# Turning the softmax shifts of quads 1 to 3 with one transpose and two small transfers

## The chip, the cores and the metric

The program runs on all 8 cores of one Trainium2 chip. Its time is the device time of the slowest core in microseconds. Cores 0 to 3 are one die, cores 4 to 7 the other.

## The reference, cut to what matters

Two decoder blocks follow each other. The first is an attention with one head and a mixture of low-rank experts; the change does not touch it. The second attends with 16 heads of 32 columns over 2048 keys, with a mask, and then a low-rank feed-forward layer:

```python
q = _split_heads(query @ Wq + bq)          # 16 heads of depth 32
k = _split_heads(key @ Wk + bk)
v = _split_heads(value @ Wv + bv)
logits = jnp.einsum('bhqd,bhkd->bhqk', q, k) * scale
logits = logits + mask.astype(logits.dtype) * NEG
attn = jax.nn.softmax(logits, axis=-1)
out = jnp.einsum('bhqk,bhkd->bhqd', attn, v)
```

A softmax in this form needs, for each query and head, the maximum over the 2048 keys before anything is exponentiated. That maximum, negated, is the "shift".

## The kernel before, in words

Each core owns 256 queries (`OWN`, two tiles of 128, `QT` = 2) of one batch. The second attention is `second_stage`. The 16 heads are worked in 4 quads (`QUADS`) of 4 heads (`HPQ`). Every quad is gone through twice.

In the first pass a tile (`score_tile`, L1083) is 128 queries by 512 keys of one head, a matmul of 512 columns into one of three PSUM banks (`FIRST`); VectorE takes the row maximum of it (L1217). A quad has 4 x 2 x 4 = 32 such tiles. In the second pass a step `g` (64 in all, 16 for each quad) is 128 keys by 256 queries for the 4 heads: four matmuls of 256 columns (`second`, L1277) into the two-bank buffers `SECOND`, one exponential of 1024 columns on ScalarE (L1138), and then the products with the values (`values`, L1289). GpSimd adds the exponentials of two steps (L1114), and TensorE sums each such pair with a matmul against ones (`sum_pair`, L1296).

The shift reaches the scores through the matmul itself: the operand `q_aug[u]` of a quad has 100 rows, 96 for the three-part product of queries and keys, rows 96 and 97 (`K_SHIFT` to `K_MASK`) for the shift in two parts, and 2 for the mask. `shift_of(u)` on VectorE (L1161 to L1167) makes the 16 columns of the tile `shift` (4 heads by 2 query tiles by 2 parts), with queries along the partitions. They must be turned, so that queries lie along the free dimension, and they must land in partitions 96 and 97. Before the change `turn_shift` does it with a slice of 98 columns for each of the 8 pairs of columns, so that the pair ends in partitions 96 and 97: eight transposes (L1247) in two banks, and two copies of 2 x 512 by VectorE (`move_shift`, L1172). Quad 0 has the second copy on ScalarE (L1131).

The order of TensorE is written out by hand. A period `p` (32 of them, 8 for each quad) is `second(2p)`, the first-pass work in place 0, `second(2p+1)`, that in place 1, `visit(p-1)` (the values of two steps and the sum of a pair), and that in place 2. `first_pass_order` puts the tiles of quad u+1 beside the steps of quad u. Tiles of quads 2 and 3 end in place 2 of period 5 of the quad before, those of quad 1 in place 1. The turn stands at the head of place 0 of period 7 (`TURN_PERIOD` = `QP - 1`), one period before the first step of the next quad. The waits of `first` (L1250) include the loads of the queries and keys (`query_ready`, `head_ready`) ahead of every tile.

SyncE loads the keys of later heads (`load_head`, L1058) in order; the load of heads 10 to 13 waits until the 16 steps of quad 0 have been issued through TensorE, that of heads 14 and 15 until the 32 of quads 0 and 1. The weights of the last stage follow.

Of the kernel before, what the change touches and what calls it, by code (L numbers as in the profile page):

```python
# [8 lines left out]
F32 = mybir.dt.float32  # L9
F32R = mybir.dt.float32r  # L10
I32 = mybir.dt.int32
ALU = mybir.AluOpType
ACT = mybir.ActivationFunctionType
# [3 lines left out]
P = 128  # L17
# [3 lines left out]
QT = OWN // P  # L21
# [4 lines left out]
KT = SK // P  # L26
# [6 lines left out]
HPQ = P // HD  # L33
# [10 lines left out]
K_SHIFT = 3 * HD  # L44
K_MASK = K_SHIFT + 2
# [99 lines left out]
STEPS = QUADS * KT  # L145
HEAD_SLOTS = 10
FIRST_TILES = HPQ * QT * NCH
NM = HPQ * QT
# [8 lines left out]
def cols(c):  # L157
    return slice(c * P, (c + 1) * P)
# [16 lines left out]
def memory(nc, ctx):  # L175
# [6 lines left out]
    m = Shared()  # L182

    def sb(name, shape, dt=F32):
        return ctx.enter_context(nc.sbuf_tensor(name, shape, dt))
# [20 lines left out]
    m.early_max, m.part_max, m.row_max = sb("early_max", [P, NM, 2]), sb("part_max", [P, NM, NCH]), sb("row_max", [P, NM])  # L206
    m.shift_hi = sb("shift_hi", [P, NM], F32R)
    m.shift = sb("shift", [P, K_SHIFT + 2 * NM])
    m.inverse = sb("inverse", [P, OWN])

    base = (nc.sbuf_base + 31) // 32 * 32
# [71 lines left out]
def first_stage(nc, d, s, sh, m, sem):  # L283
# [511 lines left out]
    def tensor(pe):  # L795
# [65 lines left out]
        for step in ORDER:  # L861
# [104 lines left out]
            elif kind == "query1":  # L966
# [10 lines left out]
PERIODS, QP = STEPS // 2, KT // 2  # L977
# [6 lines left out]
QUAD1_SLOTS = {p: (2, 2, 1) for p in range(6)}  # L984
LATER_SLOTS = {-2: (0, 1, 1), -1: (1, 1, 1), 0: (1, 1, 1), 1: (1, 2, 1), 2: (2, 2, 1), 3: (2, 2, 1), 4: (2, 2, 1),
               5: (2, 2, 1)}
TURN_PERIOD = QP - 1


def first_pass_order():  # L990

    beside = [[[], [], []] for _ in range(PERIODS)]
    before = []
    for u in range(1, QUADS):
        start = (u - 1) * QP
        tiles = [("tile", u, h, t, n) for h in range(HPQ) for t in range(QT) for n in range(NCH)]
        slots = QUAD1_SLOTS if u == 1 else LATER_SLOTS
        places = [(start + p, place) for p, counts in slots.items() for place, n in enumerate(counts) for _ in range(n)]  # L1000
        if u == 1:
            before, tiles = tiles[:LED], tiles[LED:]
        assert len(places) >= len(tiles)
        for tile, (p, place) in zip(tiles, places):
            beside[p][place].append(tile)
        at = beside[start + TURN_PERIOD][0]
        at[0:0] = [("turn", u, 0), ("turn", u, 1)]
    return before, beside


def second_stage(nc, d, s, sh, m, sem):

    ps = sh.ps
    FIRST, SECOND, BOTH, LAST_SUM = (0, 1, 4), (2, 5), 7, 4
    k_aug, q_aug, v_sb, probs, pair_sum, o_all = m.k_aug, m.q_aug, m.v_sb, m.exps, m.pair_sum, m.o_all
    part_max, row_max, shift_hi, shift = m.part_max, m.row_max, m.shift_hi, m.shift
    ones, ident, inverse, both = m.ones, m.ident, m.inverse, m.bo0

    head_loaded = [sem(f"head_loaded{i}") for i in range(HEAD_SLOTS)]
    q_loaded, q_rows_loaded = [sem(f"q_loaded{i}") for i in range(H)], [sem(f"q_rows_loaded{i}") for i in range(QUADS)]  # L1020
    turn0_done = sem("turn0_done")
    first_done, first_read = sem("first_done"), sem("first_read")
    shift_step, shift_moved = sem("shift_step"), sem("shift_moved")
    second_done, exp_done, values_done = sem("second_done"), sem("exp_done"), sem("values_done")
# [5 lines left out]
    before, beside = first_pass_order()  # L1030
    first_order = before + [x for period in beside for place in period for x in place]
    first_at = {x: i for i, x in enumerate(first_order)}
    sh.first_count = len(first_order)
    SHIFT_STEPS = 4

    def pair_ready(j):

        return (pair_added, j + 1) if j < POOL_PAIRS else (pair_by_dve, j - POOL_PAIRS + 1)
# [34 lines left out]
    def query_ready(pe, u, h):  # L1073
        pe.wait_ge(q_rows_loaded[u], 16)
        pe.wait_ge(q_loaded[u * HPQ + h], 48)

    def head_ready(pe, u, h):
        head = u * HPQ + h
        pe.wait_ge(head_loaded[head % HEAD_SLOTS], 32 + 48 * (head // HEAD_SLOTS + 1))

    def score_tile(out, u, h, t, n):

        return nc.tensor.matmul(out, q_aug[u][:, h, cols(t)],  # L1083
                                k_aug[(u * HPQ + h) % HEAD_SLOTS][:, n * 512:(n + 1) * 512], start=True, stop=True)

    def shift_rows(u, half, bank):

        return (q_aug[u][K_SHIFT:K_MASK, 2 * half:2 * half + 2, :],
                ps[K_SHIFT:K_MASK, bank, :].rearrange("l (h q) -> l h q", h=2))

    sh.load_head, sh.load_q, sh.head_ready, sh.score_tile = load_head, load_q, head_ready, score_tile
    sh.load_q_rows, sh.query_ready = load_q_rows, query_ready
# [29 lines left out]
    def scalar(act):  # L1122
        def move_both(u):
            act.wait_ge(values_done, (u + 1) * KT)
            act.wait_ge(sums_done, (u + 1) * QP)
            if u > 0:
                act.wait_ge(o_scaled, u)
            nc.scalar.activation(both[:, :], ps[:, BOTH, :], ACT.Copy).then_inc(both_moved, 1)

        act.wait_ge(turn0_done, 2)  # L1130
        nc.scalar.activation(*shift_rows(0, 1, SECOND[0] + 1), ACT.Copy).then_inc(shift_moved, 1)  # L1131
        for g in range(STEPS):
            act.wait_ge(second_done, g + 1)
            if g >= P_SLOTS:
                act.wait_ge(values_done, g - P_SLOTS + 1)
                act.wait_ge(*pair_ready((g - P_SLOTS) // 2))
            at = SECOND[g % 2]
            nc.scalar.activation(probs[g % P_SLOTS][:, :, :].rearrange("p (a b) q -> p a (b q)", a=2),  # L1138
                                 ps[:, at:at + 2, :], ACT.Exp).then_inc(exp_done, 1)
            if g % 2 == 1 and g >= KT:  # L1140
                u, at = g // KT - 1, g % KT // 2
                if at == MOVE_AT:
                    move_both(u)
                elif at == BIAS_AT:
                    act.wait_ge(o_scaled, u + 1)
                    nc.scalar.activation(o_all[:, u, :], o_all[:, u, :], ACT.Identity, bias=m.bv1[:, u:u + 1]
                                         ).then_inc(o_biased, 1)

    def vector(dve):
        v = nc.vector  # L1150
# [17 lines left out]
                                   in1=shift_hi[:, :].bitcast(F32), op0=ALU.mult, op1=ALU.subtract  # L1168
                                   ).then_inc(shift_step, 1)

        def move_shift(u, half, bank):
            return v.tensor_copy(*shift_rows(u, half, bank))  # L1172

        def add_pairs(j):

# [33 lines left out]
        def first(x):  # L1209
            i = first_at[x]  # L1210
            dve.wait_ge(first_done, i + 1)
            bank = FIRST[i % len(FIRST)]
            if x[0] == "turn":
                move_shift(x[1], x[2], bank).then_inc(first_read, 1)
                return
            _, u, h, t, n = x
            v.tensor_reduce(part_max[:, h * QT + t, n:n + 1], ps[:, bank, :], AX_X, ALU.max).then_inc(first_read, 1)  # L1217
            if (h, t, n) == (HPQ - 1, QT - 1, NCH - 1):
                shift_of(u)

        shift_of(0)
        dve.wait_ge(turn0_done, 1)
        move_shift(0, 0, SECOND[0]).then_inc(shift_moved, 1)
        for x in before:
            first(x)
        for p in range(PERIODS):
# [12 lines left out]
    def tensor(pe):  # L1239
        mm = nc.tensor.matmul  # L1240

        def turn_shift(u, half, bank):

            pe.wait_ge(shift_step, (u + 1) * SHIFT_STEPS)
            for i in range(2 * QT):
                at = 2 * (half * 2 * QT + i)
                last = nc.tensor.transpose(ps[0:K_MASK, bank, cols(i)], shift[:, at:at + K_MASK], ident[:, :])  # L1247
            return last

        def first(x):  # L1250
            i = first_at[x]
            bank = FIRST[i % len(FIRST)]
            if i >= len(FIRST):
                pe.wait_ge(first_read, i - len(FIRST) + 1)
            else:
                pe.wait_ge(sh.dve_done, DVE_AT[("early", EARLY - 1)])
                pe.wait_ge(sh.act_done, ACT_AT[("v", NCH - 1, CT - 1)])
            if x[0] == "turn":
                last = turn_shift(x[1], x[2], bank)
            else:  # L1260
                _, u, h, t, n = x
                query_ready(pe, u, h)
                head_ready(pe, u, h)
                last = score_tile(ps[:, bank, :], u, h, t, n)
            last.then_inc(first_done, 1)

        def second(g):
            u, kt = divmod(g, KT)
            if kt == 0 and u > 0:
                pe.wait_ge(first_read, first_at[("turn", u, 1)] + 1)  # L1270
            if g >= 2:
                pe.wait_ge(exp_done, g - 1)
            else:
                pe.wait_ge(shift_moved, 2)
                pe.wait_ge(sh.act_done, ACT_AT[("v", NCH - 1, CT - 1)])
            for h in range(HPQ):
                last = mm(ps[:, SECOND[g % 2] + h // 2, h % 2 * OWN:(h % 2 + 1) * OWN],  # L1277
                          k_aug[(u * HPQ + h) % HEAD_SLOTS][:, cols(kt)], q_aug[u][:, h, :], start=True, stop=True)
            last.then_inc(second_done, 1)
# [48 lines left out]
            values(STEPS - 1)  # L1328

        for half in range(2):  # L1330
            turn_shift(0, half, SECOND[0] + half).then_inc(turn0_done, 1)
        for x in before:
            first(x)
        for p in range(PERIODS):
# [10 lines left out]
        last_visit()  # L1345

    return sync, gpsimd, scalar, vector, tensor


# [169 lines left out]
def build(nc, d, out):  # L1519
# [4 lines left out]
    with ExitStack() as ctx:  # L1524
        def sem(name):
            return ctx.enter_context(nc.semaphore(name))

        m = memory(nc, ctx)

        sh = Shared()  # L1530
# [73 lines left out]
```

## Time and profile before

| what | value |
|---|---|
| median of three runs | 344.18 us |
| the three runs | 343.83, 344.18, 347.47 us |
| the profiled execution | 347.5 us |
| its span on the slowest core (core 4) | 345.8 us |
| spans of the eight cores | 340.5 to 345.8 us |
| TensorE busy on core 4 | 327.8 us |

The profile is one execution, followed on its slowest core. Its span is 1.7 us shorter than the time of that execution, the rest lying around the first and last instruction. The second attention stage runs from about 203 us to 312 us of the span. Times on its clock are "us from the span's start". A line such as L1277 is a line of the kernel before.

### The profile page before, as it was taken

The numbers are of one execution on the slowest core, as the hardware profiler recorded it, in microseconds if no ns is written. First come the engines' busy times: TensorE is split into PE (matmuls) and PEld (weight loads), VectorE is DVE, ScalarE is ACT, GpSimd is POOL, SyncE is SP. The second block draws the span as 40 slices with busy tenths as digits, with TensorE's granted clock in tenths as the row PEclk, the third lists the DMA queues.
The fourth block names the chain that finished last, engine by engine and source line by source line (L and its number), as shares of the span: only waits on it lengthen the run. The fifth ranks groups of instructions, "written<-read, shape, count | busy, mean of one in ns | idle before, by whom it ended". The sixth has DMA issues, their size and how long they took to land.

```text
span 345.8 us, 6346 instructions; the slowest of 8 cores (340.5 to 345.8 us)
## 1 busy us (share of the span) xinstructions
PE 327.8 (95%) x2401; PEld 258.4 (75%) x2401; DVE 223.1 (65%) x383; ACT 150.3 (43%) x235; POOL 115.4 (33%) x94
## 2 busy tenths in 40 slices
PE   1999997999999889999999999999999999999896
PEld 1888986898899878677888866666666666564695
DVE  5483742988737762723648888887886984785411
ACT  1374313314827351051321144565555565982363
POOL 5030300600670062480400007657756757300400
PEclk9999999999999999999999999999999999999999
DMA  6999999499699359640635117109604990000001
GB/s 162 307 309 300 138 194 276 146 173 203 173 165 204 120 116 224 175 93 0 140 89 130 51 50 168 36 2 230 138 0 121 293 216 14 0 2 2 2 16 46
DMA packets 23214, 45.18 MB, mean 131 GB/s; under 512 B 4618, under 2 KB 7690, under 8 KB 21500
## 3 DMA queue, kind: packets, MB, share of 16 engines
q1 hardware_dynamic: 22892, 44.76, 54.0%
q8 instruction: 20, 0.33, 0.4%
q10 hardware_dynamic: 292, 0.01, 0.1%
q14 instruction: 10, 0.08, 0.1%
HBM read 34.03 MB, written 8.93 MB: 124 GB/s over the span
## 4 chain that ended last, share of the span: by engine, by line
PE 74%; DMA 15%; DVE 5%; ACT 3%; SPq 1%; POOL 1%; issue 1%; DVEq 0%; ACTq 0%
PE ps L164 15%; PE ps L898 13%; PE ps L1083 9%; PE ps L1289 9%; PE ps L1277 8%; PE ps L858 6%; DMA scratch_k<-k_part 5%; DMA stage<-in_ctxT 5%; DMA stage<-in_wv 5%; PE ps L1296 4%; DVE part_max L1217 3%; PE ps L1491 2%; PE ps L1485 2%; PE ps L1455 2%; PE ps L932 2%; ACT ctxT L512 1%
## 5 line engine op out<-in xcount | busy, mean ns | idle before, releaser
L1138 ACT ACTIVATE exps<-ps 128x1024 f32<-128x1024 f32 x64 | 62.9, 1024 | 40.6 <-PE ps L1277 40.6
L1114 POOL TENSOR_TENSOR pair_sum<-exps,exps 128x1024 f32<-128x1024 f32 x24 | 57.2, 2385 | 66.8 <-ACT exps L1138 66.8
L1217 DVE TENSOR_REDUCE part_max<-ps 128x1 f32<-128x512 f32 x96 | 61.3, 681 | 13.7 <-PE ps L1083 13.4
L898 PE MATMUL ps<-w_kv,ctxT 128*128 128x512 f32 x192 | 48.6, 397 | 2.4 <-POOL w_kv L482 2.4
L1083 PE MATMUL ps<-k_aug,q_aug 100*128 100x512 f32 x128 | 48.1, 429 | 0.8 <-DVE part_max L1217 0.7
L164 PE MATMUL ps<-ctxT,w_kv 128*128 128x512 f32 x192 | 45.0, 391 | 0.2 <-POOL ctxT L482 0.2
L898 PEld LDWEIGHTS ps<-w_kv,ctxT 128*128 128x128 f32 x192 | 35.8, 188 | 11.1 <-DVE oT L761 2.6
L1277 PEld LDWEIGHTS ps<-q_aug,k_aug 100*128 100x128 f32 x256 | 36.9, 188 | 6.8 <-issue 2.1
L164 PEld LDWEIGHTS ps<-ctxT,w_kv 128*128 128x128 f32 x192 | 35.6, 188 | 7.7 <-issue 0.4
L1277 PE MATMUL ps<-q_aug,k_aug 100*128 100x256 f32 x256 | 40.5, 286 | 0.0
L1289 PE MATMUL ps<-exps,v_sb 128*32 128x256 f32 x512 | 34.4, 385 | 0.0
L1083 PEld LDWEIGHTS ps<-k_aug,q_aug 100*128 100x128 f32 x128 | 23.0, 188 | 14.9 <-DVE part_max L1217 10.9
L569 ACT ACTIVATE v_sb<-ps 128x512 f32<-128x512 f32 x16 | 9.6, 598 | 48.5 <-PE ps L898 48.5
L164 PE MATMUL ps<-folded,ctxT 128*128 128x258 f32 x192 | 23.8, 283 | 2.1 <-DVE k_part L718 2.1
L566 ACT ACTIVATE k_part<-ps,bk 128x512 fp32r<-128x512 f32 x16 | 10.9, 687 | 34.1 <-PE ps L164 20.9
L164 PEld LDWEIGHTS ps<-folded,ctxT 128*128 128x128 f32 x192 | 23.5, 189 | 2.5 <-DVE k_part L718 2.3
L718 DVE SCALAR_TENSOR_TENSOR k_part<-ps,bk,k_part 128x512 fp32r<-128x512 f32 x16 | 11.7, 739 | 19.1 <-ACT k_part L566 17.9
L766 DVE TENSOR_REDUCE early_max<-ps 128x1 f32<-128x1024 f32 x16 | 19.5, 1224 | 5.2 <-PE ps L1083 5.2
L1289 PEld LDWEIGHTS ps<-exps,v_sb 128*32 128x32 f32 x512 | 13.5, 109 | 12.4 <-issue 5.4
L932 PE MATMUL ps<-exps_high,ctx_high 128*128 128x258 f32 x64 | 18.3, 285 | 0.0
L932 PE MATMUL ps<-exps_high,ctx_low 128*128 128x258 f32 x64 | 18.1, 282 | 0.0
L932 PE MATMUL ps<-exps_low,ctx_high 128*128 128x258 f32 x64 | 18.0, 282 | 0.0
(194 smaller groups left out, 495.7 us busy)
## 6 DMA issues: line engine op xcount, KB each, us to landing
k_aug<-scratch_k SPq DMA_DIRECT2D x48, 256.0 KB
scratch_k<-k_part SPq DMA_DIRECT2D x32, 256.0 KB, 10.1
stage<-in_ctxT SPq DMA_DIRECT2D x4, 1024.0 KB, 17.7
stage<-in_ctx SPq DMA_DIRECT2D x4, 1024.0 KB, 10.7
q_aug<-q_part SPq DMA_DIRECT2D x48, 32.0 KB, 1.9
w_q_v<-in_wq0T SPq DMA_DIRECT2D x4, 256.0 KB, 7.2
w_k<-in_wk SPq DMA_DIRECT2D x1, 1024.0 KB, 11.0
stage<-in_wk SPq DMA_DIRECT2D x1, 1024.0 KB, 14.3
```

Source lines behind the costliest of these rows:

```text
L164: last = nc.tensor.matmul(out, w, x, start=(k == 0), stop=(k == len(pairs) - 1))
L766: v.tensor_reduce(m.early_max[:, i // 2, i % 2:i % 2 + 1], ps[:, at:at + 2, :].rearrange("p n k -> p (n k)"), AX_X, ALU.max).then_inc(dve_ ...
L858: last = mm(out, w, x, start=(k == 0), stop=(k == len(pairs) - 1))
L898: last = mm(out, w, x, start=(j == 0), stop=(j == len(pairs) - 1))
L932: last = mm(ps[:, c, 0:NT], rows[a][:, k, cols(c)], exps[b][:, k, :], start=(n + k + i == 0), stop=(n == NCH - 1 and k == CT - 1 and i == ...
L1083: return nc.tensor.matmul(out, q_aug[u][:, h, cols(t)], k_aug[(u * HPQ + h) % HEAD_SLOTS][:, n * 512:(n + 1) * 512], start=True, stop=True)
L1114: nc.gpsimd.tensor_tensor(pair_sum[j % 2][:, :, :], probs[2 * j % P_SLOTS][:, :, :], probs[(2 * j + 1) % P_SLOTS][:, :, :], ALU.add).then_ ...
L1138: nc.scalar.activation(probs[g % P_SLOTS][:, :, :].rearrange("p (a b) q -> p a (b q)", a=2), ps[:, at:at + 2, :], ACT.Exp).then_inc(exp_do ...
L1217: v.tensor_reduce(part_max[:, h * QT + t, n:n + 1], ps[:, bank, :], AX_X, ALU.max).then_inc(first_read, 1)
L1277: last = mm(ps[:, SECOND[g % 2] + h // 2, h % 2 * OWN:(h % 2 + 1) * OWN], k_aug[(u * HPQ + h) % HEAD_SLOTS][:, cols(kt)], q_aug[u][:, h, : ...
L1289: last = mm(ps[h * HD:(h + 1) * HD, BOTH, 0:OWN], v_sb[kt // CT][:, kt % CT, (u * HPQ + h) * HD:(u * HPQ + h + 1) * HD], probs[g % P_SLOTS ...
L1296: last = mm(ps[h * HD:(h + 1) * HD, bank, at:at + OWN], ones[:, 0:HD], exps[:, h, :], start=begin, stop=end, skip_group_check=True)
```

## The change

The shifts of quad 0 are turned as before. For quads 1 to 3 one transpose takes all 16 columns into 16 partitions of a bank, one copy of 16 x 128 by VectorE brings them to a new tile `shift_rows`, and two transfers issued from ScalarE's queue gather them into rows 96 and 97 of `q_aug[u]`: one takes the even rows (8 x 128 values, 4 KB), one the odd. The turn stands one period earlier, in place 1 of period 6 of the quad before. The two transfers are issued behind the exponential of step 14 of a quad. The first step of the next quad waits for both to land, where it had waited for VectorE's copy. Ahead of tiles the waits for queries and keys stand only before the first tile of each head.

```diff
+    m.shift_rows = sb("shift_rows", [2 * NM, P], F32R)
...
-TURN_PERIOD = QP - 1
+TURN_PERIOD, SEND_STEP = QP - 2, KT - 2
+SHIFT_ROWS = 2 * HPQ * QT
...
-        at = beside[start + TURN_PERIOD][0]
-        at[0:0] = [("turn", u, 0), ("turn", u, 1)]
+        beside[start + TURN_PERIOD][1].append(("turn", u))
...
+    def send_shift(act, u):
+
+        act.wait_ge(first_read, first_at[("turn", u)] + 1)
+        for part in range(2):
+            act.dma_start(q_aug[u][K_SHIFT + part:K_SHIFT + part + 1, :, :].rearrange("l h (t q) -> l (h t) q", t=QT).bitcast(F32),
+                          m.shift_rows[part:2 * NM:2, :].bitcast(F32)).then_inc(shift_sent, 16)
...
+            if g % KT == SEND_STEP and g + KT < STEPS:
+                send_shift(act, g // KT + 1)
...
+        def move_shift(u, bank):
+
+            if u > 1:
+                dve.wait_ge(shift_sent, 32 * (u - 1))
+            return v.tensor_copy(m.shift_rows[:, :], ps[0:SHIFT_ROWS, bank, 0:P])
...
+        def turn_shift(u, bank):
+
+            pe.wait_ge(shift_step, (u + 1) * SHIFT_STEPS)
+            return nc.tensor.transpose(ps[0:SHIFT_ROWS, bank, 0:P], shift[:, K_SHIFT:K_SHIFT + SHIFT_ROWS], ident[:, :])
...
-                query_ready(pe, u, h)
-                head_ready(pe, u, h)
+                if (t, n) == (0, 0):
+                    query_ready(pe, u, h)
+                    head_ready(pe, u, h)
...
             if kt == 0 and u > 0:
-                pe.wait_ge(first_read, first_at[("turn", u, 1)] + 1)
+                pe.wait_ge(shift_sent, 32 * u)
```

## Rows read from the trace of the kernel before

**Rows 1.** The page: span, and the chain that ended last, by engine.
```profile
span 345.8 us, 6346 instructions; the slowest of 8 cores (340.5 to 345.8 us)
PE 74%; DMA 15%; DVE 5%; ACT 3%; SPq 1%; POOL 1%; issue 1%; DVEq 0%; ACTq 0%
```

**Rows 2.** The chain of waits: start us, us, what. First turn, then third, with surroundings.
```profile
227.14 1.15 PE ps L1277 x8
228.29 0.23 PE ps L1083
...
230.38 0.47 PE ps L1277 x4
230.85 0.88 PE ps L1247 x8
231.73 0.24 PE ps L1083
...
234.54 0.47 PE ps L1277 x4
...
290.07 0.88 PE ps L1247 x8
290.94 0.47 PE ps L1277 x4
...
295.00 0.63 PE ps L1296 x8
```

**Rows 3.** Timeline of VectorE: start us, us, engine, line, operation, tiles; shifts of quads 0 to 3.
```profile
202.62 0.16 DVE L1167 SCALAR_TENSOR_TENSOR shift<-row_max,shift_hi 128x8 f32<-128x8 f32 x1
227.21 1.47 DVE L1164 TENSOR_SCALAR shift_hi<-row_max 128x8 fp32r<-128x8 f32 x1
228.79 0.16 DVE L1167 SCALAR_TENSOR_TENSOR shift<-row_max,shift_hi 128x8 f32<-128x8 f32 x1
231.33 1.31 DVE L1172 CAST q_aug<-ps 2x512 fp32r<-2x512 f32 x2 [0.21 <-PE ps L1247]
258.48 0.16 DVE L1167 SCALAR_TENSOR_TENSOR shift<-row_max,shift_hi 128x8 f32<-128x8 f32 x1
288.30 0.16 DVE L1167 SCALAR_TENSOR_TENSOR shift<-row_max,shift_hi 128x8 f32<-128x8 f32 x1
```

**Rows 4.** Timeline of TensorE, its weight loads (PEld) and matmuls (PE), same columns.
```profile
202.83 0.88 PEld L1247 LDWEIGHTS ps<-ident,shift 128*98 128x98 f32 x8 [0.17 <-DVE shift L1167]
202.93 1.04 PE L1247 MATMUL ps<-ident,shift 128*98 128x128 f32 x8
228.13 0.39 PE L1083 MATMUL ps<-k_aug,q_aug 100*128 100x512 f32 x1
257.99 0.40 PE L1083 MATMUL ps<-k_aug,q_aug 100*128 100x512 f32 x1
287.90 1.07 PE L1289 MATMUL ps<-exps,v_sb 128*32 128x256 f32 x16
234.15 0.54 PEld L1277 LDWEIGHTS ps<-q_aug,k_aug 100*128 100x128 f32 x3
292.78 0.54 PEld L1277 LDWEIGHTS ps<-q_aug,k_aug 100*128 100x128 f32 x4 [0.41 <-issue]
```

**Rows 5.** Timeline of ScalarE, then of GpSimd, same columns.
```profile
227.85 1.94 ACT L1138 ACTIVATE exps<-ps 128x1024 f32<-128x1024 f32 x2 [1.66 <-PE ps L1277]
230.89 1.02 ACT L1138 ACTIVATE exps<-ps 128x1024 f32<-128x1024 f32 x1 [1.09 <-PE ps L1277]
226.27 2.38 POOL L1114 TENSOR_TENSOR pair_sum<-exps,exps 128x1024 f32<-128x1024 f32 x1 [1.45 <-ACT exps L1138]
229.87 2.38 POOL L1114 TENSOR_TENSOR pair_sum<-exps,exps 128x1024 f32<-128x1024 f32 x1 [1.22 <-ACT exps L1138]
```

**Rows 6.** ScalarE's queue issue of 2 KB, SBUF loads q_aug<-q_part of 32 KB, time to landing.
```profile
L498 ACTq DMA_DIRECT2D bk<-in_bk x1: 443/443/443, 1.8 to 1.8; - x1
...
DMA to landing us min/median/max: 1.8/1.9/4.5
```

**Rows 7.** Timeline of SyncE's issues, and a window: PE, PEld, DVE, ACT, POOL, clock, DMA share, GB/s.
```profile
232.48 5.64 SPq L1058 DMA_DIRECT2D k_aug<-scratch_k  x12
234.00:236.00 2.00, 2.00 (x19) 1.62 (x19) 1.40 (x3) 0.95 (x2) 1.98 (x1) 1.00 0.98 238
```

**Rows 8.** Line L1083 in the stage: what ended its idle time (us, times).
```profile
  DVE part_max L1217: 11.6, 34
```

More of the change, by code:

```diff
@@ L1020, in second_stage @@
     q_loaded, q_rows_loaded = [sem(f"q_loaded{i}") for i in range(H)], [sem(f"q_rows_loaded{i}") for i in range(QUADS)]
-    turn0_done = sem("turn0_done")
+    turn0_done, shift_sent = sem("turn0_done"), sem("shift_sent")
     first_done, first_read = sem("first_done"), sem("first_read")
@@ L1084, in score_tile, with shift_rows @@
                                 k_aug[(u * HPQ + h) % HEAD_SLOTS][:, n * 512:(n + 1) * 512], start=True, stop=True)
-    def shift_rows(u, half, bank):
-        return (q_aug[u][K_SHIFT:K_MASK, 2 * half:2 * half + 2, :],
+    def shift_rows(half, bank):
+        return (q_aug[0][K_SHIFT:K_MASK, 2 * half:2 * half + 2, :],
                 ps[K_SHIFT:K_MASK, bank, :].rearrange("l (h q) -> l h q", h=2))
+    def send_shift(act, u):
[3 more added lines that the diff above has]
+                          m.shift_rows[part:2 * NM:2, :].bitcast(F32)).then_inc(shift_sent, 16)
     sh.load_head, sh.load_q, sh.head_ready, sh.score_tile = load_head, load_q, head_ready, score_tile
@@ L1130, in scalar @@
         act.wait_ge(turn0_done, 2)
-        nc.scalar.activation(*shift_rows(0, 1, SECOND[0] + 1), ACT.Copy).then_inc(shift_moved, 1)
+        nc.scalar.activation(*shift_rows(1, SECOND[0] + 1), ACT.Copy).then_inc(shift_moved, 1)
         for g in range(STEPS):
@@ L1169, in shift_of @@
                                    ).then_inc(shift_step, 1)
-        def move_shift(u, half, bank):
-            return v.tensor_copy(*shift_rows(u, half, bank))
+        def move_shift(u, bank):
+            if u > 1:
+                dve.wait_ge(shift_sent, 32 * (u - 1))
+            return v.tensor_copy(m.shift_rows[:, :], ps[0:SHIFT_ROWS, bank, 0:P])
         def add_pairs(j):
@@ L1213, in first @@
             if x[0] == "turn":
-                move_shift(x[1], x[2], bank).then_inc(first_read, 1)
+                move_shift(x[1], bank).then_inc(first_read, 1)
                 return
@@ L1222, in vector @@
         dve.wait_ge(turn0_done, 1)
-        move_shift(0, 0, SECOND[0]).then_inc(shift_moved, 1)
+        v.tensor_copy(*shift_rows(0, SECOND[0])).then_inc(shift_moved, 1)
         for x in before:
@@ L1240, in tensor, with turn_first_shift @@
         mm = nc.tensor.matmul
-        def turn_shift(u, half, bank):
-            pe.wait_ge(shift_step, (u + 1) * SHIFT_STEPS)
+        def turn_first_shift(half, bank):
+            pe.wait_ge(shift_step, SHIFT_STEPS)
             for i in range(2 * QT):
@@ L1258, in first @@
             if x[0] == "turn":
-                last = turn_shift(x[1], x[2], bank)
+                last = turn_shift(x[1], bank)
             else:
                 _, u, h, t, n = x
-                query_ready(pe, u, h)
-                head_ready(pe, u, h)
+                if (t, n) == (0, 0):
+                    query_ready(pe, u, h)
+                    head_ready(pe, u, h)
                 last = score_tile(ps[:, bank, :], u, h, t, n)
@@ L1330, in tensor @@
         for half in range(2):
-            turn_shift(0, half, SECOND[0] + half).then_inc(turn0_done, 1)
+            turn_first_shift(half, SECOND[0] + half).then_inc(turn0_done, 1)
         for x in before:
```

## The prediction

> **What bounds the kernel now.** I read the page first, then the chain of waits over the second attention stage, then the timelines around the three turns, engine by engine, and last the transfers. The page shows that the chain that ended last is 74% TensorE [rows 1], and within the stage the chain is an almost unbroken run of TensorE work: steps, tiles, values and sums follow each other, and the turns stand in it at 0.88 us each for eight transposes, 0.11 us apiece [rows 2]. There are three such turns in the part that changes (230.85, 260.72 and 290.07 us, all of 0.88 us; the first and last are shown). So whatever TensorE saves or loses there moves the end one for one. One stretch of some 5 us in the period after each of the first two boundaries is bounded by VectorE, but its start waits for a tile of TensorE, so it moves along and absorbs nothing. The profiled execution took 347.5 us, 3.3 us above the median of 344.18; all sums below are differences in it, and I add them to the median.
>
> **Removed.** Three turns of 0.88 us leave the chain: -2.64 us. VectorE loses two copies of together 1.31 us for each quad [rows 3] and gets one of 128 columns instead of twice 512; by the row per column that is about 0.2 us (between 0.16, the shortest VectorE row shown, and 0.66, one old copy). Old copies ran while GpSimd was busy from 229.87 us and were not held [rows 3, 5], so this one should not be either. VectorE had waited for TensorE in these periods, so this is worth nothing by itself.
>
> **Added at the new place: a wait for the shifts.** The turn now stands right behind the two steps of period 6. There the shifts are not ready. Step by step, for quad 1: VectorE's last shift instruction ends at 228.79 + 0.16 = 228.95 us [rows 3]. It is that late because the instruction ahead, `shift_hi`, took 1.47 us, where GpSimd's addition ended at 226.27 + 2.38 = 228.65 [rows 3, 5]. Quad 0 shows what follows: from the end at 202.78 to the weight load at 202.83 it took 0.05 us, and 0.10 us more to the first transpose at 202.93 [rows 3, 4]. With 0.11 us for the transpose the next tile could start at 228.95 + 0.05 + 0.10 + 0.11 = 229.21, where it started at 228.13 [rows 4]: 1.08 us lost. Quad 2: 258.64 + 0.26 = 258.90 against 257.99: 0.91 us. Quad 3, where the values come next: 288.46 + 0.26 = 288.72 against 287.90: 0.82 us. Together 2.81 us. One period later this same delay was covered by a values visit and a tile, which is why the old place paid nothing for it. Queued behind the waiting transpose are the next tile, the values of two steps and a pair sum; ScalarE has its two exponentials to do meanwhile and GpSimd its addition, so nobody else is late first. Removal and wait nearly cancel: -2.64 + 2.81 = +0.17 us. Bounds for the transpose: nothing, or 0.27 us (202.93 to the end of eight at 203.97 is 1.04, less seven starts of 0.11), so +-0.5 us over three.
>
> **Added: two transfers ahead of the next quad.** Count from T, the end of step 14 of the quad (230.85 for the first boundary). The exponential of step 14 starts 0.04 us after it and takes 1.02 [rows 2, 5]. Each issue takes some 0.44 us of ScalarE's queue and an SBUF to SBUF load lands 1.9 us from its issue [rows 6] (1.8 to 4.5). TensorE, without the turn, wants the operand at the weight load of the next quad's first step: 234.15 - 231.73 = T + 2.42 at the first two boundaries, but 292.78 - 290.94 = T + 1.84 at the third, where no tiles lie between [rows 2, 4].
> Everything hangs on when ScalarE's queue issues. If it issues while the exponential runs, the second transfer starts at T + 0.04 + 0.44 and lands at T + 2.38: no wait at the first two boundaries, 0.55 us at the third. If it waits for the end of the exponential, it lands at T + 1.06 + 0.44 + 1.9 = T + 3.40: waits of 1.0, 1.0 and 1.6 us. No row has a transfer issued behind an instruction of ScalarE. The nearest is that two exponentials take 1.94 us, less than twice 1.02 [rows 5]: the second, which has semaphores of its own to pass, begins before the first has ended, so the queue had gone past its waits by then. I take the early issue. The Trainium skill, PSUM — Partial Sum Buffer, section "Engine vs sequencer instructions", says the same of sequencer work: "the sequencer only waits for prior instructions to be *dispatched* to the engine, not to complete"; by it the sum is that of the early issue, and no row here shows a transfer doing so.
> Behind the issues ScalarE has the exponential of step 15. Early, the two issues end at about T + 0.9, before the first exponential does (T + 1.06), and cost nothing. Late, they push it by 0.9 us, which is under TensorE's own wait. GpSimd's addition for the pair then ends about 2.4 us after that exponential; at the third boundary TensorE had waited 0.2 us for it at 295.00 (0.63 against 0.43 us) [rows 2], which a wait of 0.55 us takes over: -0.2 us.
>
> **The waits ahead of tiles.** 84 tiles lose their waits for queries and keys. After a visit the weight load idles 0.41 us before a step [rows 4], and as long before a tile, although a tile has more waits: I take 0. The bound is a gain of 0.05 us (the release time above) for each of the 34 loads that VectorE held [rows 8], 1.7 us; below nothing there is no reason for a loss.
>
> **Sum:** +0.17 + 0.55 - 0.2 + 0 = +0.5 us, so 344.18 + 0.5 = 344.7 us. This is "same": I use 1% (3.4 us) as about what a measurement of this kernel can tell from no change.
>
> **Rivals.**
> *Late issue.* ScalarE's queue triggers only when the exponential is done. For it: no row shows the contrary for a transfer. Against it: the overlap of exponentials. Price: waits of 1.0 + 1.0 + 1.6 = 3.6, less 0.2, plus 0.17: +3.6, 347.8 us. Worse, SyncE now issues its 12 key loads (3 MB) from the end of step 15, about T + 0.7, before the small transfers; at 238 GB/s a load of 256 KB is 1.1 us [rows 7], and one in front at each of two boundaries gives +5.8, 350.0 us. I price the rival at 348.9. It decides once the second transfer lands more than 1.2 us late of TensorE at each boundary. The Trainium skill, DMA: Bandwidth & Descriptors, section "Queues, rings and completion order", has each engine go round its queues a packet at a time, which bounds the delay by what one such packet holds; no run here shows it.
> *Crowding in spite of early issue.* The loads of SyncE and the small ones meet anyway and land as late as the slowest q_aug load, 4.5 us [rows 6] instead of 1.9: 2 x 2.56 us more (T + 4.98 - T - 2.42), 349.8 us. Against it: SyncE's issue comes 0.2 us or more after the second small one.
> *A gain.* The waits ahead of tiles do cost: -1.7 us and 343.0 us. A gain over 1% would need more than the removed turns and this together without any wait for shifts, -4.3 us; the timelines put the shifts later than the step in all three quads, so I leave it little.
>
> **Chances.** Forecast 0.60, late issue 0.20, crowding 0.07, gain 0.13. The first and the last are within 1%, but for 0.03 of unseen gain; the late issue and crowding are slower by over 1%, except for a fifth of the late issue just under it. So faster 0.03, same 0.73, slower 0.24. The range holds forecast and gain and the lower part of the late issue: 342.8 to 348.9 us, about 8 in 10. The likeliest case alone: 343.7 to 346.0.
>
> **What the profile after will show.** One transpose for each of quads 1 to 3, its weight load idle 0.6 to 1.0 us for VectorE's shift (L1167 of before) where I say the gain goes. ScalarE's queue rows for the two transfers inside the exponential's time if the early issue holds, behind it if not. The weight load of the first step of quads 1 and 2 without a wait for a transfer, that of quad 3 waiting about 0.5 us. A copy of 16 x 128 of about 0.2 us. I am wrong if the transfers take over 2.3 us to land, if ScalarE's issues hold the next exponential, or if the transpose does not wait.

## The result

The changed kernel takes 354.62 us (median of four runs, 352.64 to 358.79) where the kernel before takes 344.24 us; the ratio is 1.0247 with a 95% interval of 1.0188 to 1.0305. It is slower by some 8 to 10 us, above my range of 342.8 to 348.9 and far from 344.7.

The page of the changed kernel, span and the chain that ended last, answers to [rows 1].

```profile
span 353.5 us, 6140 instructions; the slowest of 8 cores (347.1 to 353.5 us)
PE 71%; DMA 15%; DVE 7%; ACT 3%; issue 1%; POOL 1%; SPq 1%; ACTq 0%; DVEq 0%
```

Three lines of the table of cores (span, and mean granted clock of TensorE, that is the share of its full speed that the chip lets it run at):

```profile
core 2: 353.5 us, clock 0.986
core 3: 347.1 us, clock 0.998
core 4: 348.1 us, clock 0.994
```

TensorE's share of the chain fell from 74 to 71%, and the cores no longer have the same granted clock: in the kernel before all had 0.998 or 1.000. So there are two things to find, one in the chain and one in the clock.

Core 3 is the undisturbed one. Its timeline around the first turn answers to [rows 3], [rows 4] and [rows 5] (start us, us, engine, line, operation, tiles):

```profile
225.14 0.16 DVE L1177 SCALAR_TENSOR_TENSOR shift<-row_max,shift_hi 128x8 f32<-128x8 f32 x1
225.44 0.27 PE L1266 MATMUL ps<-ident,shift 128*16 128x128 f32 x1 [0.80 <-DVE shift L1177]
225.75 0.28 DVE L1185 CAST shift_rows<-ps 16x128 fp32r<-16x128 f32 x1 [0.45 <-PE ps L1266]
228.51 1.02 ACT L1146 ACTIVATE exps<-ps 128x1024 f32<-128x1024 f32 x1 [2.37 <-PE ps L1296]
228.52 1.42 ACTq L1096 DMA_DIRECT2D q_aug<-shift_rows  x2
229.22 4.84 SPq L1059 DMA_DIRECT2D k_aug<-scratch_k  x10
230.07 1.02 ACT L1146 ACTIVATE exps<-ps 128x1024 f32<-128x1024 f32 x1 [0.53 <-PE ps L1308]
232.76 0.54 PEld L1296 LDWEIGHTS ps<-q_aug,k_aug 100*128 100x128 f32 x4 [1.80 <-DMA q_aug<-shift_rows]
```

Three readings. The transpose waits for VectorE's shift (0.80 us idle), as forecast. The two transfers are issued together with the start of the exponential (228.52 beside 228.51), as forecast. But the weight load of the next quad's first step waits 1.80 us for the landing, where I had no wait at all at this boundary. In the chain of waits of the same core the second transfer stands from its issue at 229.30 to its landing at 232.72 (columns: start us, us, what); I had put 1.9 us for it:

```profile
228.51 0.75 ACT exps L1146
229.26 0.04 issue
229.30 3.42 DMA q_aug<-shift_rows
232.72 0.04 issue
232.77 0.74 PE ps L1296 x4
```

To see where time is lost, I take from each trace the starts of the 32 visits (values of two steps, then a pair sum), counted from the first weight load of quad 0's turn, and subtract those of the same core of the kernel before. That is worked out from the timeline rows of TensorE and good to some 0.03 us. Core 3, changed kernel, which kept its full clock through the stage:

| visit (turns of quads 1, 2, 3 stand ahead of 5, 13, 21; the next quads begin ahead of 7, 15, 23) | start before, us | later in the changed kernel, us |
|---|---|---|
| 4 | 22.83 | -0.02 |
| 5 | 25.64 | 1.26 |
| 6 | 29.80 | 0.37 |
| 7 | 33.07 | 2.14 |
| 12 | 52.48 | 2.13 |
| 13 | 55.52 | 3.23 |
| 14 | 59.66 | 2.37 |
| 16 | 66.41 | 4.09 |
| 21 | 85.11 | 4.99 |
| 22 | 88.56 | 4.11 |
| 24 | 93.91 | 5.05 |
| 31 | 111.15 | 5.05 |

At each boundary the time first grows by 0.9 to 1.3 us (the wait for shifts), falls by 0.86 to 0.89 (the turn that no longer stands in the next period), then grows again by 1.8, 1.7 and 0.9 us. The stage, from that weight load to the first matmul of the output projection, lasts 111.6 to 111.7 us on every core of the kernel before and 116.7 us on core 3 of the changed one; six other cores have 118.4 to 118.6 and core 2 has 121.2. What goes beyond 5 us is mostly the clock's, as the runs below show; on core 2 there is also a second landing that took 4.93 us instead of 3.50.

### The profile page after: what moved, and what is told of

Read it like the earlier page. It is cut to its first block, busy times and chain, and to the rows that moved or that the text cites. A ratio compares the mean times of both kernels' runs of the same rounds, so it can differ in the third digit from the quotient of the medians.

```text
span 353.5 us, 6140 instructions; the slowest of 8 cores (347.1 to 353.5 us)
## 1 busy us (share of the span) xinstructions
PE 331.3 (94%) x2380; PEld 258.5 (73%) x2380; DVE 220.7 (62%) x380; ACT 150.6 (43%) x235; POOL 114.5 (32%) x94
## 4 chain that ended last, share of the span: by engine, by line
PE 71%; DMA 15%; DVE 7%; ACT 3%; issue 1%; POOL 1%; SPq 1%; ACTq 0%; DVEq 0%
PE ps L164 15%; PE ps L899 13%; PE ps L1084 8%; PE ps L859 7%; PE ps L1308 7%; PE ps L1296 6%; DMA scratch_k<-k_part 5%; DMA stage<-in_wv 4%; DVE part_max L1230 4%; PE ps L1315 3%; DMA w_k<-in_wk 3%; DMA q_aug<-shift_rows 2%; PE ps L1510 2%; PE ps L1504 2%; PE ps L1474 2%; PE ps L933 2%
## 5 line engine op out<-in xcount | busy, mean ns | idle before, releaser
L899 PE MATMUL ps<-w_kv,ctxT 128*128 128x512 f32 x192 | 50.1, 406 | 2.0 <-POOL w_kv L483 2.0
L1296 PE MATMUL ps<-q_aug,k_aug 100*128 100x256 f32 x256 | 41.4, 292 | 4.8 <-DMA q_aug<-shift_rows 4.8
L899 PEld LDWEIGHTS ps<-w_kv,ctxT 128*128 128x128 f32 x192 | 36.9, 194 | 11.1 <-DVE oT L762 2.2
L1308 PE MATMUL ps<-exps,v_sb 128*32 128x256 f32 x512 | 35.8, 398 | 0.0
```

The costliest lines, as they stand in the source:

```text
L899: last = mm(out, w, x, start=(j == 0), stop=(j == len(pairs) - 1))
L1308: last = mm(ps[h * HD:(h + 1) * HD, BOTH, 0:OWN], v_sb[kt // CT][:, kt % CT, (u * HPQ + h) * HD:(u * HPQ + h + 1) * HD], probs[g % P_SLOTS ...
```

## The experiments

Each comparison is with the kernel before on the same chip. On the chips of these runs that kernel takes 361.8 us, not 344, because the granted clock is lower there ahead of the second stage (0.81 from 18 to 178 us on core 0 of the run that has only the waits ahead of tiles changed); within the stage it is full, so stage lengths are compared directly and times by ratio.

### The transfers without a wait for them

```diff
-            act.dma_start(q_aug[u][K_SHIFT + part:K_SHIFT + part + 1, :, :]...
+            act.dma_start(m.spare[K_ROWS + part:K_ROWS + part + 1, :, :]...
...
-                pe.wait_ge(shift_sent, 32 * u)
+                pe.wait_ge(first_read, first_at[("turn", u)] + 1)
```

Not shown here: TensorE waits for the landing only ahead of step 8 of the quad, where it has long come.

> Both transfers of each quad still leave ScalarE's queue at the same place, but go to spare rows, and the first step of the next quad waits only for VectorE's copy; the shifts of quads 1 to 3 stay zero. The one thing taken away is the wait for landing. Theory (the loss is the wait for landing and the clock that falls behind it; the new place of the turn and the issues cost little): the stage from the first turn of quad 0 to the output projection lasts 112 us on every core (111.6 before, 116.7 to 121.2 after), the granted clock is 1.0 in it, and the time is 344.2 to 345.5 us. Rival (the new place, or ScalarE's queue busy with issues, is what costs): stage over 115 us, time over 348.

Ratio 1.0053 (1.0033 to 1.0073); stage 113.4 to 113.6 us on all cores, clock 1.00. The wait for landing is worth 3.3 us of the 5.0, so the theory holds in the main, but 1.8 us remain where I expected 0.4. By visits on core 0: +1.27 at visit 5 and +0.39 at 6; +0.55 at 8; +0.81 at 14; +0.83 at 22; and +1.77 at 24. So 0.8 us are left over three boundaries (0.65 of it at the turns themselves, 0.16 between visits 7 and 8, whose cause stays open), and the third boundary loses another 0.94 us with no landing to wait for.

### Key loads held back until the shifts have landed

```diff
             sp.wait_ge(second_done, KT * ((head - HEAD_SLOTS) // HPQ + 1))
+            sp.wait_ge(shift_sent, 32 * ((head - HEAD_SLOTS) // HPQ + 1))
```

> As the changed kernel, but SyncE's loads of heads 10 to 15 (and what is behind them) also wait until the small transfers of the same boundary have landed. Theory (crowding): the second transfer then lands about 1.8 us from its issue at all three boundaries, as at the third now, instead of 3.4; the wait at the first two boundaries shrinks from 1.4 to about 0.2 us, the one at the third stays about 0.7; stage 113 to 114 us, time 345.5 to 347.5. Rival (landing from this queue is slow beside running exponentials and has nothing to do with the key loads): landing stays at 3.4 us at the first two boundaries and the time at 353 to 355.

Ratio 1.0065 (1.0043 to 1.0087); stage 113.4 to 113.6 us, the same as with no wait at all. Timeline of core 0 at the first boundary, then the third:

```profile
245.65 1.43 ACTq L1097 DMA_DIRECT2D q_aug<-shift_rows  x2
248.24 5.68 SPq L1060 DMA_DIRECT2D k_aug<-scratch_k  x12
...
305.30 1.29 ACTq L1097 DMA_DIRECT2D q_aug<-shift_rows  x2
307.75 1.01 PEld L1297 LDWEIGHTS ps<-q_aug,k_aug 100*128 100x128 f32 x8 [1.07 <-DMA q_aug<-shift_rows]
```

SyncE starts when both have landed: 248.24 is 1.8 us behind the second issue (245.65 plus 0.79 for the first). With the key loads beside it it took 3.4 us. Nothing else was changed, so crowding with SyncE's key loads is what made the landing late at the first two boundaries. That the third has no such loads and a landing of 1.8 us (305.30 + 0.66 to 307.75, less the release) agrees.

The packets in the traces show where the time goes. On core 3 of the changed kernel the eight rows of the second transfer start 1.82 to 2.17 us behind its issue and in the midst of key packets of 8 KB that take 0.3 to 0.8 us each; with the keys held back (core 0) they start after 1.28 to 1.34 us. From the last row's start to the landing it is 1.24 us there and 0.40 here.

### The wait filled with matmuls

```diff
+                pe.wait_ge(exp_done, g - 1)
+                for _ in range(14 if u < QUADS - 1 else 5):
+                    mm(ps[:, SECOND[g % 2], 0:OWN], k_aug[u * HPQ % HEAD_SLOTS][:, cols(0)], q_aug[u - 1][:, 0, :],
+                       start=True, stop=True)
                 pe.wait_ge(shift_sent, 32 * u)
```

> As the changed kernel, but ahead of the wait for landing TensorE does matmuls whose result is overwritten: 14 of 256 columns (about 1.65 us) at the first two boundaries, 5 at the third. Landing is no earlier. Theory (part of the loss is TensorE's clock, which falls to its lower level after the wait): with the wait filled the granted clock stays 1.0 in the stage on nearly all cores, the stage is 116.7 to 117.5 us, the time 349 to 351.5. Rival (the clock falls for another reason, or the fill just delays): clock still falls to 0.66 in some window of 5 us on most cores, time 354 or more.

Ratio 1.0156 (1.0122 to 1.0190). The stage is 116.6 to 117.2 us, granted clock 1.00 on all eight cores. The fill buys no landing (on core 0 the visits come as late as on core 3 of the changed kernel: +5.0 us at the end), it only keeps TensorE at work. TensorE's timeline on core 0, first boundary:

```profile
247.59 0.50 PE L1084 MATMUL ps<-k_aug,q_aug 100*128 100x512 f32 x1
247.93 1.84 PE L1291 MATMUL ps<-q_aug,k_aug 100*128 100x256 f32 x14
249.61 0.71 PE L1300 MATMUL ps<-q_aug,k_aug 100*128 100x256 f32 x4
```

The same core from 200 to 320 us (window, us, busy of PE, PEld, DVE, ACT, POOL, then granted clock, DMA share, GB/s):

```profile
200.00:320.00 120.00, 116.79 (x1053) 79.75 (x1055) 89.30 (x143) 60.02 (x67) 59.40 (x27) 1.00 0.38 97
```

### The changed kernel again, beside these

> The changed kernel itself, on one chip with the runs beside it. Theory: waits for landing of 1.4, 1.4 and 0.7 us beyond the usual gap, stage 116.7 us where the clock holds; if the granted clock falls to its lower level for some microseconds behind a wait, 118.5 us and more on those cores. If the clock never falls here, the ratio to the kernel before is about 1.015 (5 us), as with the wait filled by matmuls; if it falls as in the first trace, 1.02 to 1.03.

Ratio 1.0216 (1.0187 to 1.0245), 369.9 against 361.8 us. Two cores kept their clock: stage 116.8 and 116.7 us. The others fell once, 118.2 to 119.0, and core 5 twice, 120.4 us. Filling the wait was thus worth about 0.6% of the whole, by two ratios from different chips whose intervals just meet; the stages show it more plainly, 120.4 us on the slowest core against 117.2. Work that computes nothing made the kernel faster. Windows of core 4, then of core 0 (window, us, busy of PE, PEld, DVE, ACT, POOL, then granted clock, DMA share, GB/s):

```profile
248.00:250.00 2.00, 0.41 (x1) 0.10 (x1) 0.69 (x1) 0.24 (x1) 1.69 (x1) 1.00 0.89 223
250.00:252.00 2.00, 1.89 (x13) 1.41 (x13) 0.69 (x1) 1.11 (x2) 0.66 (x1) 0.84 1.03 250
252.00:254.00 2.00, 2.00 (x21) 0.97 (x24) 0.69 (x1) 0.83 (x1) 1.10 (x1) 0.50 0.97 205
254.00:256.00 2.00, 2.00 (x17) 1.21 (x10) 0.73 (x2) 0.88 (x2) 1.26 (x1) 0.81 1.10 246
...
248.00:250.00 2.00, 1.09 (x15) 0.32 (x5) 0.69 (x1) 0.89 (x1) 1.03 (x1) 1.00 0.88 211
250.00:252.00 2.00, 1.27 (x9) 1.22 (x10) 0.26 (x1) 0.49 (x1) 1.32 (x1) 1.00 1.01 242
252.00:254.00 2.00, 2.00 (x28) 0.99 (x27) 1.13 (x2) 1.47 (x3) 0.47 (x1) 1.00 1.00 217
```

On core 4 TensorE's matmuls stand still for 1.69 us, it takes up work again, and then the grant goes to 0.50 (1.2 GHz, the lower of its levels) for 3.4 us; on core 0, with a wait of 1.65 us, it stays at 1.00. Why one core falls and another not stays open. On core 5 a visit at the low level looks like this, where the same 16 matmuls elsewhere take 1.07 us:

```profile
250.51 0.74 PE L1296 MATMUL ps<-q_aug,k_aug 100*128 100x256 f32 x4 [1.56 <-DMA q_aug<-shift_rows]
252.21 1.94 PE L1308 MATMUL ps<-exps,v_sb 128*32 128x256 f32 x16
```

One fall costs 1.4 to 1.9 us of stage (118.2 to 118.6 against 116.7, in both traces of the changed kernel; 2.2 on core 7 of this one, with a second landing of 3.77 us in it). The time of the program is that of its slowest core, and in both traces one core of the eight fell twice.

### The transfers one step later

```diff
-TURN_PERIOD, SEND_STEP = QP - 2, KT - 2
+TURN_PERIOD, SEND_STEP = QP - 2, KT - 1
```

> As the changed kernel, but the two transfers are issued behind the exponential of step 15 instead of 14. Theory (issue goes out when that exponential starts, and the wait for landing counts one for one): the exponential of step 15 starts about 1.1 to 1.4 us later than that of step 14, so each of the three waits grows by about 1.2 us: stage 120 us at full clock (+8.5 on before), and the longer waits make the clock fall on more cores: ratio 1.025 to 1.04. Rival (the landing is bound by something later, such as the key loads): stage unchanged at 116.7 to 118.5.

Ratio 1.0431 (1.0380 to 1.0481), a little above what I expected; stage 122.9 to 126.9 us. Core 0 at the first boundary:

```profile
246.03 1.03 ACT L1146 ACTIVATE exps<-ps 128x1024 f32<-128x1024 f32 x1 [2.37 <-PE ps L1296]
246.74 0.75 ACTq L1096 DMA_DIRECT2D q_aug<-shift_rows  x1
246.95 1.01 ACT L1146 ACTIVATE exps<-ps 128x1024 f32<-128x1024 f32 x1
251.79 0.53 PEld L1296 LDWEIGHTS ps<-q_aug,k_aug 100*128 100x128 f32 x4 [3.31 <-DMA q_aug<-shift_rows]
```

The issue at 246.74 comes even ahead of the start of the exponential that it stands behind (246.95). It had only to wait for that instruction's semaphores, which a step of TensorE released 0.7 us after the first. So it is 0.7 us later, not the 1.1 to 1.4 that I expected; the wait still grew by 1.34 us (visit 7 on core 0: +3.63 against +2.30), because the second transfer, issued at 247.52, was now wholly behind the key loads and took 4.2 us (4.0 to 5.8 us on the eight cores). The clock fell at both of the first two boundaries on every core, for 3.4 or 6.8 us each time. The wait counts in full, with the clock on top of it.

### The waits ahead of tiles alone

```diff
-                query_ready(pe, u, h)
-                head_ready(pe, u, h)
+                if (t, n) == (0, 0):
+                    query_ready(pe, u, h)
+                    head_ready(pe, u, h)
```

> The kernel before with only one part of the change: the waits for queries and keys stand only before the first tile of each head. Theory of the prediction: nothing, ratio 1.000, stage 111.6 us. Rival: each of the 34 loads that VectorE held starts 0.05 us sooner, stage 110 us, ratio 0.995.

This is the kernel before with only that edit. Ratio 1.0001 (0.9983 to 1.0019), stage 111.6 to 111.7 us: nothing.

### The place alone, and the sender alone

```diff
-        beside[start + TURN_PERIOD][1].append(("turn", u))
+        beside[start + TURN_PERIOD][2][0:0] = [("turn", u)]
```

> As the changed kernel, but the turn stands in place 2 of period 6, behind the values and the pair sum; the transfers still leave ScalarE's queue at step 14. Theory (the two losses are separate): the waits for the shifts, 1.28, 1.10 and 0.91 us by the visits of the run with the transfers unhooked, vanish, those for landing stay as in the changed kernel: stage 113.4 us where the clock holds, 115 and more where it falls, ratio 1.010 to 1.016. Rival (a wait for shifts only moves the wait for landing, so that one of the two was free): stage 116 us and more at full clock, ratio about 1.02.

Medians 365.77 against 361.77 us (no interval could be formed for this one), 1.011. Stage 113.4 to 114.1 us on the five cores with a full clock, 115.2 to 115.6 on the three where it fell. The waits for shifts are gone: on core 0 visits 5, 13 and 21 no longer stand out, and at visit 6 it is 0.90 us ahead of the kernel before. The place costs 3.1 us of stage (113.7 on core 0 against 116.7), on its own and not in exchange for the landing.

```diff
         for u in range(1, QUADS):
+            send_shift(sp, u)
             for head in range(HPQ * (u + 1) + 2, min(HPQ * (u + 2) + 2, H)):
...
-            if g % KT == SEND_STEP and g + KT < STEPS:
-                send_shift(act, g // KT + 1)
```

> As the changed kernel, with the turn at its new place 1 of period 6, but the transfers issued by SyncE right after VectorE's copy. Theory: all three land before TensorE wants them, so only the waits for the shifts remain: 1.28 + 1.10 + 0.91 = 3.3 less 3 x 0.88 = 2.64 is +0.65 us, stage 112.3 us, clock full, ratio 1.001 to 1.003. Rival (transfers crowd with the key loads whichever queue issues them): waits for landing of over 1 us remain and the stage is over 115 us.

Ratio 1.0036 (1.0023 to 1.0049), stage 112.7 to 113.4 us. No wait for landing at the first two boundaries on any core (the second transfer lands after 1.74 to 1.81 us). Core 0 has none at the third either, yet loses 0.45 us there: visit 22 is +0.65, visit 24 +1.08. By the chain that is GpSimd; no run here takes its addition out of the way. Its addition of the last pair of a quad starts behind the exponential of step 15 and takes 2.38 us, and without the turn in TensorE's way TensorE arrives at the pair sum before it. With the issues on ScalarE's queue that exponential came later still (the chain of the changed kernel on core 3, third boundary):

```profile
292.16 0.63 ACTq L1096
...
292.91 1.03 ACT exps L1146
293.95 0.07 issue
294.01 2.39 POOL pair_sum L1122
```

This is the 0.94 us that the unhooked run kept at its third boundary: 0.45 us for GpSimd as such, and about as much for the exponential held by two issues. It also covers the landing there: the changed kernel loses 0.94 us at this boundary, the same as the one that waits for no landing.

Five cores of this run did wait for a landing at the third boundary, core 1 the longest:

```profile
302.95 1.39 SPq L1096 DMA_DIRECT2D q_aug<-shift_rows  x2
...
307.68 1.01 PEld L1295 LDWEIGHTS ps<-q_aug,k_aug 100*128 100x128 f32 x8 [1.56 <-DMA q_aug<-shift_rows]
```

There the second transfer took 3.9 us (3.3 to 3.9 on the five) with no key load near. A fetch of instructions, one packet of 16 KB that takes 0.9 to 1.4 us, falls into the same microseconds on all eight cores, and the packets tell the two groups apart. On the five that waited it starts 1.9 to 2.2 us behind the first issue, and one of the eight rows of the second transfer starts only when the fetch ends (core 1: fetch from 2.18 to 3.58 us, row at 3.57; the other seven rows start at 2.04 to 2.20). On the three that did not wait it starts at 2.3 to 2.9 us, when all eight rows have started. No run moved the fetch, so this is a reading of the trace and not an experiment.

### Both together

Turn in place 2 of period 6, sender SyncE, both edits as above.

> The turn moves to place 2 of period 6, behind the values and the pair sum, where the shifts are ready, and the two transfers are issued by SyncE, which idles there, as soon as VectorE has copied. Theory: no wait for the shifts, transfers land ahead of the key loads (which come behind them in the same queue), ScalarE is free: seven transposes of 0.11 us saved at each of three boundaries, -2.3 us, and waits of together about 0.7 us left, most at the third boundary: stage 110 us, time 342 to 343.5. Rival (a transfer needs about 3.4 us in any queue here): waits of 0.8 us and more at each boundary, time 345 to 348.

Ratio 0.9966 (0.9927 to 1.0004), stage 109.5 to 109.6 us on all cores. The interval includes 1; a longer measurement of the same kernel narrows it.

> The version with the turn in place 2 of period 6 and the transfers issued by SyncE, in more rounds. Theory: the stage is 109.5 us on every core (2.1 us under the kernel before), the clock holds at its higher level through the stage, ratio 0.994 with an interval below 1. Rival: the 2.1 us are lost again outside the stage or by other cores, ratio 0.998 to 1.003.

Ratio 0.9939 (0.9919 to 0.9959), 359.83 against 361.77 us; stage 109.5 to 109.6 us, clock 1.00. Core 0, first boundary and the third:

```profile
244.58 0.28 DVE L1184 CAST shift_rows<-ps 16x128 fp32r<-16x128 f32 x1 [0.65 <-PE ps L1265]
244.88 1.39 SPq L1096 DMA_DIRECT2D q_aug<-shift_rows  x2
246.32 5.75 SPq L1059 DMA_DIRECT2D k_aug<-scratch_k  x12
...
302.63 1.38 SPq L1096 DMA_DIRECT2D q_aug<-shift_rows  x2
305.24 1.00 PEld L1295 LDWEIGHTS ps<-q_aug,k_aug 100*128 100x128 f32 x8 [0.41 <-DMA q_aug<-shift_rows]
```

The transfers leave right behind VectorE's copy and ahead of the key loads. By visits on core 0: -0.88 at 6, -1.71 at 14, -2.57 at 22, which is 0.88, 0.84 and 0.86 us for seven transposes and their places in the order, and then 0.4 us given back at the third boundary. This version is faster than both kernels, than the kernel before by 0.6%.

## Why the prediction was wrong

**Removed turns, -2.64 us:** right. The version with both edits shows 2.57 us.

**Wait for the shifts, +2.81 us:** the mechanism right, the size too small. Measured in the visits of the unhooked run: 1.27, 1.12 and 0.91 us, 3.30 in all. The first lone transpose starts 0.14 us behind the shift and the next matmul 0.27 us behind it (the chain of core 3: 225.31 issue 0.14, 225.44 transpose 0.27), where I had 0.15 and 0.11. The 0.11 us of a transpose was the spacing in a row of eight [rows 2], and one that stands alone does not have it. I had named 0.27 as the bound; it is what held. The net of place and removal is +0.65 us, not +0.17.

**Early issue:** right, the row on core 3 shows 228.52 beside 228.51, and the run with the later step shows an issue ahead of the exponential in front of it. The Trainium skill, PSUM — Partial Sum Buffer, section "Engine vs sequencer instructions", has the sequencer wait only until the instructions ahead are dispatched, and is borne out here by a transfer (246.74 beside 246.95). But the issue itself took 0.75 and 0.63 us, not 0.44, so on core 3, where step 14 ends at 228.49, the second went out at T + 0.81, not T + 0.48.

**"SyncE's issue comes 0.2 us or more after the second small one":** this is the step that failed. With the longer issues SyncE's first key load (229.22) goes out ahead of the second small transfer (229.30). I had priced what then follows as a rival, crowding, at 4.5 us of landing, and given it 0.07. Measured: 3.3 to 3.7 us instead of 1.8, and on core 2 once 4.9; held-back key loads give 1.8 again. A distance of 0.2 us, got from an issue time that had been read off a transfer of another shape, was no ground for 0.07. The two landing waits that TensorE really pays are 1.6 and 1.7 us beyond the unhooked run, 3.3 us.

The order of the two issues is not all, their distance counts too. At the second boundary the key load goes out 0.03 us behind the second small transfer (261.05 and 261.08 on core 3), and the landing still takes 3.50 us. Two rows of the timeline of core 3 of the changed kernel, then one of its chain:

```profile
260.39 1.31 ACTq L1096 DMA_DIRECT2D q_aug<-shift_rows  x2
261.08 2.67 SPq L1059 DMA_DIRECT2D k_aug<-scratch_k  x6
...
261.05 3.50 DMA q_aug<-shift_rows
```

The first small transfer, 0.7 us ahead of the key load, lands after 1.76 to 1.87 us on core 3, and so does the second in the version with both edits, where it is 0.7 us ahead too (1.74 to 1.82 us on all cores, at both boundaries). With the key loads 0.7 to 0.8 us in front it takes 4.0 to 5.8 us. Whether the 0.2 us that I had counted on would have been enough, no run shows.

**Issues cost ScalarE nothing:** wrong at the third boundary. They end at T + 1.3 there (292.79 on core 3, where step 14 ends at 291.48), not T + 0.9, and hold the exponential of step 15; GpSimd's addition and the pair sum behind it are late next. The 0.2 us that I let the landing wait take over went the other way: GpSimd binds there with some 0.45 us when TensorE waits for no transfer and none is issued from ScalarE (cores 0, 2 and 4 of the run with the sender alone).

**The clock:** missing altogether. I summed waits at full clock, since the kernel before never left it. At full clock the loss is 5.0 us, which would have given 349.2 us, near the late-issue rival's 348.9 but by another mechanism. That alone is above my range. The rest is 3.7 us on the slowest core of the repeated run and 4.5 us on that of the first (120.4 and 121.2 against 116.7 us of stage). Of the 4.5 some 1.4 us, and of the 3.7 some 0.4, are a longer wait for landing (2.87 and 1.82 us at the second boundary, where core 3 has 1.46). What is left, about 3 us in each, is TensorE at its lower level behind these waits, twice for 3.4 us. It is shown by the filled wait: the landings are as late, and the stage is 116.6 to 117.2 us on all cores instead of up to 120.4.

**Waits ahead of tiles, 0:** right, 1.0001.

So the 5.0 us at full clock are 0.65 (place, net of the removed turns), 3.5 (the first two boundaries, of which undoing the wait for landing gives back 3.3) and 0.94 (the third boundary). Place and landing were each found again by undoing them. Of the 0.94 us, about half goes when the issues leave ScalarE's queue; that the other half is GpSimd's addition is read from the chain.

## What to carry to other kernels

A small transfer that TensorE waits for must leave its queue well before bulk loads that become free at the same event: 0.03 us ahead was not enough, 0.7 us was. Placing it ahead of them in the same queue, as soon as its source is ready, left no wait at the two boundaries where bulk loads start. A wait on a saturated TensorE is not worth its length but its length and the chance of the clock falling behind it, on the worst of eight cores. And an instruction moved earlier to make room for a latency needs its own input at the new place: the third place of the same period cost nothing where the second cost 3.3 us.

## What the runs showed of the hardware that I had not expected

Behind waits of TensorE of 1.4 to 1.8 us (once 2.9) the granted clock went to 0.50 for 3.4 us on most cores, and not on all: of eight cores with nearly the same waits, two kept 1.00 throughout in the repeated run, one in the first. Matmuls that compute nothing prevented it on all eight. A transfer of eight rows of 512 bytes takes 0.63 to 0.75 us of the issuing queue, more than a load of 256 KB (0.30 to 0.42 us for most of those on SyncE). A transfer of 4 KB lands after 3.1 to 3.9 us (once 4.9) instead of 1.7 to 1.8 when 256 KB loads are issued within 0.1 us of it, although it comes from another queue. And a single packet of 16 KB, a fetch of instructions, held one row of such a transfer until it had ended, which made the landing 1.5 to 2.1 us later.
